# The order of the first loads: eight tiles of x ahead of the weights, eight behind

## The edit

The first load of x is cut in two. Its first eight tiles are issued ahead of the weights, with a semaphore of their own, and its other eight behind the weights; chunk 1 follows. VectorE waits for the new semaphore after the split of the weights, and for the second half by the ring's semaphore as before.

```diff
--- before.py
+++ after.py
@@ -17,6 +17,7 @@
 CHUNK = 16
 SLOTS = 2
 PIECE = 2
+AHEAD = 8
 MASKS = 2
 PREP_STEPS = 7
 
@@ -69,6 +70,7 @@
         acc = ctx.enter_context(nc.psum_tensor("acc", [P, GROUPS, 512], fp32))
 
         s_w = sem("s_w")
+        s_ahead = sem("s_ahead")
         s_ones = sem("s_ones")
         s_prep = sem("s_prep")
         s_maskrem = sem("s_maskrem")
@@ -88,8 +90,10 @@
             return x_all[:, at:at + n * BATCH]
 
         def sync_program(sp):
+            sp.dma_start(slot[0][:, 0:AHEAD * BATCH], in_dram(0, AHEAD)).then_inc(s_ahead, 16)
             sp.dma_start(raw[:, :, :].rearrange("p r c -> p (r c)"), w_all).then_inc(s_w, 16)
-            for c in range(CHUNKS):
+            sp.dma_start(slot[0][:, AHEAD * BATCH:], in_dram(AHEAD, CHUNK - AHEAD)).then_inc(s_ring[0], 16)
+            for c in range(1, CHUNKS):
                 if c >= SLOTS:
                     sp.wait_ge(s_mask, pieces_to[c - SLOTS])
                 sp.dma_start(slot[c % SLOTS], in_dram(first_tile[c], CHUNK)).then_inc(s_ring[c % SLOTS], 16)
@@ -137,6 +141,7 @@
             done(nc.vector.tensor_copy(mid, left[:, :, :]))
             done(nc.vector.tensor_tensor(low, left[:, :, :], mid, ALU.subtract))
 
+            dve.wait_ge(s_ahead, 16)
             per_chunk = CHUNK // PIECE
             with dve.Fori(0, ROUNDS) as r:
                 for s in range(SLOTS):
```

## What the kernel has to compute

```python
mask = (x > 0).astype(emb_w.dtype)                 # x: (1024, 20000) int32
ev = mask @ emb_w                                  # emb_w: (20000, 16) float32
rowsq = jnp.sum(emb_w * emb_w, axis=1)
sum_sq = mask @ rowsq
second = 0.5 * (jnp.sum(ev * ev, axis=-1) - sum_sq)
linear = g_bias + mask @ bias_w                    # bias_w: (20000, 1)
return linear + second[:, None]
```

## The kernel as it stood

| | before |
|---|---|
| median of 3 runs | 200.93 us (200.85 to 201.06) |
| profiled execution, its own time | 200.71 us |
| span of the profiled execution | 199.3 us |
| DMA queue, share of 16 engines | 97.2% |
| bytes moved | 83.30 MB, 418 GB/s over the span |
| VectorE busy | 108.9 us (55%) |
| TensorE busy | 68.9 us (35%) |

### Its profile

How to read it: one execution, slowest core, us unless ns; L and a number is a source line. 1 busy time by engine, 2 the same in 40 slices (tenths; PEclk the granted TensorE clock), 3 DMA queues, 4 the chain that set the end, 5 groups by cost and what they waited for, 6 DMA issues and landing times.

```text
span 199.3 us, 3214 instructions
## 1 busy us (share of the span) xinstructions
PE 68.9 (35%) x1264; PEld 58.2 (29%) x1264; DVE 108.9 (55%) x93; POOL 0.4 (0%) x5
## 2 busy tenths in 40 slices
PE   0000137304720571057007700760175017427374
PEld 0000025203610451056005500650164016426263
DVE  0699479208900990098019702960395049458696
POOL 0000000000000000000000000000000000000000
DMA  6999999999999999999999999999999999989992
GB/s 222 475 421 421 474 434 460 421 447 474 447 421 421 421 421 421 421 421 421 421 421 447 474 447 421 447 474 447 421 421 421 421 403 403 483 375 447 405 391 67
DMA packets 2592, 83.30 MB, mean 418 GB/s; under 512 B 416, under 2 KB 672, under 8 KB 928
## 3 DMA queue, kind: packets, MB, share of 16 engines
q1 hardware_dynamic: 2592, 83.30, 97.2%
HBM read 83.30 MB, written 0.00 MB: 418 GB/s over the span
## 4 chain that ended last, share of the span: by engine, by line
DMA 76%; DVE 11%; PE 6%; issue 3%; DVEq 2%; SPq 1%
DMA x_ring<-x_all 76%; DVE masks L127 10%; PE acc L185 6%; SPq L104 1%; DVEq L127 1%; DVEq L146 1%; DVEq L143 0%; SPq L108 0%; SPq L95 0%; DVE sums L172 0%; SPq L91 0%; DVE mask_last L166 0%; DVE sums L177 0%; DVE y L179 0%
## 5 line engine op out<-in xcount | busy, mean ns | idle before, releaser
L127 DVE TENSOR_SCALAR masks<-x_ring 128x2048 bf16 (+1 forms) x78 | 91.5, 1217 | 81.8 <-DMA x_ring<-x_all 80.5
L185 PE MATMUL acc<-weights,masks 128*128 (+1 forms) x1240 | 67.6, 222 | 105.7 <-DVE masks L127 105.7
L185 PEld LDWEIGHTS acc<-weights,masks 128*128 128x128 bf16 x1240 | 57.2, 120 | 116.1 <-issue 115.8
L196 PE MATMUL acc<-weights,ones 1*128 1x51 bf16 x8 | 0.5, 216 | 22.0 <-DVE weights L138 22.0
L196 PEld LDWEIGHTS acc<-weights,ones 1*128 1x128 bf16 x8 | 0.4, 112 | 22.0 <-DVE weights L138 22.0
L131 DVE TENSOR_TENSOR left<-raw 128x2528 f32<-128x2528 f32 x1 | 2.8, 2793 | 6.7 <-DMA raw<-w_all 6.7
L138 DVE TENSOR_TENSOR weights<-left,weights 128x2686 bf16<-128x2686 f32 x1 | 3.0, 2958 | 0.0
L136 DVE TENSOR_TENSOR left<-raw,weights 128x2686 f32<-128x2686 f32 x1 | 3.0, 2957 | 0.0
L132 DVE TENSOR_REDUCE emb_sq<-left 128x158 f32<-128x2528 f32 x1 | 2.8, 2786 | 0.0
L137 DVE CAST weights<-left 128x2686 bf16<-128x2686 f32 x1 | 1.6, 1564 | 0.0
L135 DVE CAST weights<-raw 128x2686 bf16<-128x2686 f32 x1 | 1.6, 1560 | 0.0
(11 more groups left out here) (4 smaller groups left out, 0.4 us busy)
## 6 DMA issues: line engine op xcount, KB each, us to landing
x_ring<-x_all SPq DMA_DIRECT2D x1, 6272.0 KB, 24.2
x_ring<-x_all SPq DMA_DIRECT2D x1, 4096.0 KB, 14.6
x_ring<-x_all SPq DMA_DIRECT2D x1, 2048.0 KB, 19.1
raw<-w_all SPq DMA_DIRECT2D x1, 1343.0 KB, 5.9
x_ring<-x_all SPq DMA_DIRECT2D x1, 1024.0 KB, 21.1
x_ring<-x_all SPq DMA_DIRECT2D x1, 512.0 KB, 21.9
x_ring<-x_all SPq DMA_DIRECT2D x1, 256.0 KB, 22.1
x_ring<-x_all SPq DMA_DIRECT2D x1, 192.0 KB, 22.1
```

Source lines behind the costliest of these rows:

```text
L127: return nc.vector.tensor_scalar(masks[m][:, cols], x, 0.0, None, ALU.is_gt)
L185: last = nc.tensor.matmul(acc[:, j, 0:PARTS * COLS], mask[:, j * P:(j + 1) * P], w, start=False, stop=stop)
L196: nc.tensor.matmul(acc[:, j, 0:PARTS * COLS], ones[:, :], weights[0:1, TILES + 1, :, :].rearrange("p k c -> p (k c)"), start=True, stop=Fa ...
```

## Timing with the edit

About level: a run takes 0.26% more time than it did.

The changed kernel took 201.59 us in the median of 22 runs (200.38 to 202.13), the kernel before 200.83 us beside it (200.52 to 201.07). The ratio of the means, 201.36 to 200.83, is 1.0026 (95% interval 1.0015 to 1.0037): slower by 0.26%. The 22 times lie in two groups with nothing between them: 7 from 200.38 to 200.82, mean 200.57, and 15 from 201.53 to 202.13, mean 201.73. The 22 times of before are one group. So the question is where some executions spend about 1.2 us (201.73 - 200.57) that others do not. The profiled execution is one of the lower group (200.56 us, span 199.2).

The account below looks back on a forecast made before the run. The kernel was taken as bound by its one DMA queue, 83.30 MB filling 97.2% of the span. The lead falls from 9.3 to 3.4 us and nothing is added at the end: 200.95 us, range 200.5 to 201.5.

Parts of the forecast that it names:

- likeliest case: Whole kernel: time within 0.2% of before, predicted at 200.95 us, chance 0.84.
- the weights land at 16.6 us: DMA queue at the start: eight tiles ahead take 9.7 us, so weights land at 16.6 us, before 6.69.
- their preparation ends at 31.9: Preparation of the weights after they land: it takes 15.3 us and ends at 31.9 us in place of 21.95.
- the masks of chunk 0: VectorE, first sixteen tiles: masks start about 6 us after 26.34, behind the seeding products, and end near 42.0 us.
- chunk 2 goes out at 42.2: Load of the third sixteen tiles: goes out at about 42.2 us in place of 36.3.
- the way named for slower: Late weights or a transfer start over 3.4 us empty the queue about a microsecond: 201.9 us; slower had chance 0.12.
- Chunk 1 is still arriving until 45.6, so the queue keeps 3.4 us of work: no gap.: DMA queue before the third sixteen tiles: 3.4 us of work remain, so everything later stands where it stood.
- The lead: Time from sending the third sixteen tiles' load to the second sixteen's landing at 45.6 us: falls from 9.3 to 3.4 us.

## Review

### Why the prediction missed its likeliest case

The forecast was no change (200.95 us, 0.84 for within 0.2%, 0.12 for slower). Measured was 0.26% slower: a mean of 201.36 us, and a median of 201.59 that lies above the range of 200.5 to 201.5. That the mean lies inside that range is luck of the mix: no execution took a time between 200.82 and 201.53. On another occasion, with 1 of 12 executions over 201.5 us, the same program took 0.9985 of the time before (0.9976 to 0.9994).

**The main cause.** With the weights behind eight tiles of x, the reload of the first slot (the third sixteen tiles, chunk 2) is issued at 41.93 us in place of 35.97. That is 2.3 us before the first DMA engine runs out of the chunk in flight, and in some executions it is too late for some of the sixteen engines: 15 of 22 have the longer time, and two executions with that time were traced. In one of them an engine began chunk 2 at 45.7 us in place of 45.0 at the latest, three other engines' first packets took 3.6 to 3.7 us in place of 2.4, and chunk 2 landed 1.12 us late (66.19 against 65.07), which nothing gives back on a queue that is busy for 97% of the span. In the other the last engine began at 46.3 us, and chunk 2 landed at 66.34. With the same order at the start and the reload cut in two halves, the first issued at 37.21 us, 0 of 11 executions had the longer time, beside 6 of 12 of the changed kernel on the same chip. With ten tiles ahead and the whole reload at 44.30 us, chunk 2 landed 1.98 us late in the trace, and all four executions took 202.26 to 202.48 us.

**The sum of the measured 0.53 us.** The 22 times lie in two groups. The 15 of the upper one took 201.73 - 200.83 = 0.90 us more than before, the 7 of the lower one 200.83 - 200.57 = 0.26 us less: 15/22 x 0.90 - 7/22 x 0.26 = 0.53.

**What held.** That the change moves no byte off the queue (83.30 MB before and after). That the weights land at 16.6 us (measured 16.35), that their preparation ends at 31.9 (28.65 + 2.96 = 31.61), that the masks of chunk 0, the first sixteen tiles, end at 42.0 (32.31 + 9.60 = 41.91) and chunk 2 goes out at 42.2 (its issue ran from 41.93 to 42.26; the 36.3 given for before is also the end of an issue, which began at 35.97). And the way named for slower, a queue that runs dry for about a microsecond before chunk 2, at 201.9 us: it is what happened in the upper group, at 201.53 to 202.13 us, but slower as a whole was given a chance of only 0.12.

**The step that failed.** "Chunk 1 is still arriving until 45.6, so the queue keeps 3.4 us of work: no gap." This is the step from the later reload to an end that stays where it was. Two sizes in it were off. The lead was counted from the end of the issue to the moment at which VectorE sees the landing, 45.7 us. The engines are done earlier: they start on the next chunk from 44.24 us on, the last by 45.02. The first of them had 44.24 - 41.93 = 2.3 us of lead. And the time that a transfer needs from its issue to its first packet was taken as covered by the 3.4 us, with no row for it. Measured on a queue that had run out (ten tiles ahead, reload at 44.30 us) it is 0.9 us for the first engine and 1.9 for the last, and on the queue that is just running out it reached 45.7 - 41.93 = 3.8 us for the slowest engine of one traced execution and 46.3 - 42.00 = 4.3 us in the other. A lead of 2.3 us is inside that spread, and the same program gives two times.

**What was not in the prediction.** A small gain at the start. With the first load cut in two halves and the weights still ahead of both, the kernel took 0.9989 of the time before (0.9980 to 0.9998). With two tiles ahead of the weights it took 0.9970 (0.9960 to 0.9980); there the first sixteen tiles were in at 25.97 us and not at 26.34, as the last of the sixteen engines finished them at 25.3 us and not at 25.6, the first at 24.8 in both. What of the start makes it (the size of the first packets or the order) was not taken apart. The lower group's 0.26 us under before is of that size, but it is not shown to be the same thing: in the trace of that group the second sixteen tiles are in at 45.73 us, no earlier than before (45.68).

**What stays open.** What decides in a single execution between the two groups. The share of the upper group was 15 of 22, then 1 of 12 on another occasion, then 6 of 12 on another chip. The three traced executions, one lower and two upper, issued the reload at 41.93, 41.93 and 42.00 us, and VectorE's rows up to there agree within 0.1 us. Why some first packets take 3.6 us in place of 2.4 is open too.

### What to carry to other kernels

On a kernel that lives off one full DMA queue, the lead of a reload is counted from its issue to the moment at which the first DMA engine finishes its last packet of what is in flight, not to the landing that the consumer sees; here the two were 1.5 us apart (44.24 and 45.73). On that count 2.3 us of lead cost 22 of 46 executions about 1.2 us, and 7 us (issue at 37.21, with the reload cut in two) cost none of 11; nothing was measured between them. Work that moves later at the start is free only as long as the next reload, which waits for it, keeps that lead; where it doesn't, reload a buffer in parts as the parts come free, or move less (two tiles ahead gave 0.3% where eight cost 0.26%).

### What the runs showed of the hardware

- From the issue to the first packet there is a spread over the sixteen engines, not one latency: with ten tiles ahead of the weights and the reload issued at 44.30 us, as the engines ran out (the instruction took 0.33), the first engine began at 45.2, ten by 45.5 and the last at 46.2. For a lead the last one is what counts. The Trainium skill, "DMA: Bandwidth & Descriptors", section "Specifications", gives about 0.6 us to the first byte for transfers issued by SyncE. Counted from the end of the issue at 44.63 the first engine agrees, and the last took 1.6 us; counted from its start they took 0.9 and 1.9.
- The first packets of a transfer behind a queue that has run out are slow: in the run with ten tiles ahead a byte that started between 45.0 and 45.5 us took 4.09/1311 of engine time, against 1.86/786 in an execution of the changed kernel whose queue stayed fed (from 44.0 to 44.5 us), 32% more. The row of the run with ten tiles ahead (busy share and GB/s last):

```profile
45.00:45.50 0.50, 0.30 (x7) 0.15 (x4) 0.00 (x0) 0.00 (x0) 1.00 4.09 1311
```

- With the reload issued 2.3 us before the first engine ran out of work, this kernel had two times, about 1.2 us apart, and its median changed from one set of runs to the next (201.59, 200.37 and 201.20 us for the same program).
